# A decoder layer on one core: order of loads and of output products in the mlp stage

## What was changed

SyncE loads all slices of the gate and up weights first and then all slices of the output weight. TensorE makes no output products in slots 0 to 14; after the gate and up products of slot 15 it makes all 16 chunks' output products of the first group. In the last group, tile 14's output products are made in the slots, two slots behind, instead of after slot 127; tile 15's still follow all of them.

```diff
@@ -2195,6 +2195,8 @@
                 cols = slice(n * M // SLICES, (n + 1) * M // SLICES)
                 for dst, src in ((wg, w_gate), (wu, w_up)):
                     sp.dma_start(dst[:, :, cols], src[:, cols].rearrange("(c p) m -> p c m", p=P)).then_inc(gu_in[n], 16)
+            for n in range(SLICES):
+                cols = slice(n * M // SLICES, (n + 1) * M // SLICES)
                 sp.dma_start(wo[:, n * MC // SLICES:(n + 1) * MC // SLICES, :],
                              w_out[cols, :].rearrange("(c p) o -> p c o", p=P)).then_inc(wo_in[n], 16)
             w.load_consts(sp, du, du_bias, ab_bias)
@@ -2263,6 +2265,15 @@
                     last = out_of(g * GT + r, m)
                 last.then_inc(mt_used, 1)
 
+            def out_first(n):
+
+                m = n % MC
+                pe.wait_ge(mt_ready, n + 1)
+                if m == 0:
+                    pe.wait_ge(w.out_copied, LAST * GT)
+                    pe.wait_ge(w.ab_ready, LAST * GT)
+                return out_of(TILES - 2, m)
+
             for n in range(SLOTS):
                 if n == 18:
                     pe.wait_ge(w.consts_in, 48)
@@ -2272,15 +2283,17 @@
                     w.pe_delta(pe, t)
                 gate(n)
                 up(n)
-                if n >= OUT_LAG and n < LAST * MC + OUT_LAG:
+                if n == MC - 1:
+                    for early in range(MC):
+                        out(early)
+                if n >= MC + OUT_LAG and n < LAST * MC + OUT_LAG:
                     out(n - OUT_LAG)
+                if n >= LAST * MC + OUT_LAG:
+                    out_first(n - OUT_LAG)
 
             first, second = TILES - 2, TILES - 1
-            pe.wait_ge(w.out_copied, LAST * GT)
-            pe.wait_ge(w.ab_ready, LAST * GT)
-            for m in range(MC):
-                pe.wait_ge(mt_ready, LAST * MC + m + 1)
-                last = out_of(first, m)
+            for n in range(SLOTS - OUT_LAG, SLOTS):
+                last = out_first(n)
             last.then_inc(last_out, 1)
             pe.wait_ge(silu_ready, SLOTS)
             for m in range(MC):
```

## The computation

```python
g_in, u_in = (mlp_in[..., :H], mlp_in[..., H:])            # H = 512
gate = jnp.einsum('bli,oi->blo', g_in, mlp_in_w[0])        # to M = 2048
up = jnp.einsum('bli,oi->blo', u_in, mlp_in_w[1])
mlp_out = jax.nn.silu(gate) * up
hidden_states = rat_write(hidden_states, mlp_out, mlp_wod_w, mlp_wab_w, mlp_wab_b, mlp_du_w, mlp_du_b)

def rat_write(res, y, wod_w, wab_w, wab_b, du_w, du_b):
    o_d = y @ wod_w.T
    A_B = y @ wab_w.T + wab_b
    out = o_d[..., :H]
    delta_low = o_d[..., H:]
    A_logit = A_B[..., :A_SIZE]
    B_proj = A_B[..., A_SIZE:2 * A_SIZE]
    B_skip = A_B[..., 2 * A_SIZE:]
    delta = jax.nn.softplus(delta_low @ du_w.T + du_b)
    ...
    A_neg = -jax.nn.softplus(A_logit)
    A_bar = jnp.exp(delta * A_neg)
    B_bar = (A_bar - 1.0) / (A_neg - SSM_EPS) * B_proj
    ...
    return (hs * A_full + out * B_full).reshape(b, l, H * C)
...
x = _layernorm(x + _L0_xattn_ref(x, ...), axis=-1)
```

## Where the time went without the edit

| what | us |
|---|---|
| median of 3 runs (lowest, highest) | 2975.82 (2972.36, 2975.92) |
| profiled execution, its time | 2968.95 |
| its span | 2967.2 |
| TensorE busy in the span | 2444.2 |
| gate products, busy / idle before | 249.6 / 27.5 |
| up products, busy / idle before | 244.2 / 25.2, ended by VectorE's e_mt |
| output products of 512 columns, busy / idle before | 263.7 / 0.0 |
| VectorE's product e_mt, busy / idle before | 53.0 / 467.8 |

### One profiled run, no edit

One profiled execution on the slowest core, in us unless ns is written; L12 is line 12 of the kernel. 1 busy time (PEld: TensorE's weight loads), 2 busy tenths in 40 slices (PEclk: granted clock), 3 DMA queues, 4 the chain that ended last, 5 costly groups with the idle time before them and its releaser, 6 DMA issues. The chain is left out here.

```text
span 2967.2 us, 38272 instructions
## 1 busy us (share of the span) xinstructions
PE 2444.2 (82%) x14016; PEld 1562.0 (53%) x14016; DVE 1474.0 (50%) x2749; ACT 1142.5 (39%) x1867; POOL 1121.3 (38%) x735
## 2 busy tenths in 40 slices
PE   5899958888889999656766399999999890599997
PEld 4666635555444444234445277777777660245543
DVE  2455533424345555277776003444444455167775
ACT  1222214444324444235566103232332332277772
POOL 7655300000147878554453001212212125256551
PEclk9999979999979999877877699999999995699998
DMA  5334232122122120224423800221212224844534
GB/s 198 141 115 155 85 140 93 65 87 88 46 69 63 49 67 24 97 80 137 142 94 112 287 15 15 86 89 68 85 71 85 85 85 139 159 93 110 124 95 114
DMA packets 109924, 293.08 MB, mean 99 GB/s; under 512 B 13985, under 2 KB 63649, under 8 KB 86862
## 3 DMA queue, kind: packets, MB, share of 16 engines
q1 hardware_dynamic: 97582, 245.98, 23.1%
q0 software_dynamic: 12192, 45.09, 7.6%
HBM read 219.38 MB, written 92.64 MB: 105 GB/s over the span
## 5 line engine op out<-in xcount | busy, mean ns | idle before, releaser
L1727 POOL TENSOR_TENSOR e_drive<-e_od,e_coef 128x1536 f32<-128x1536 f32 x16 | 68.4, 4276 | 668.7 <-DVE e_coef L1708 668.7
L2350 DVE TENSOR_TENSOR e_mt<-e_up_ps,e_silu 128x256 f32<-128x256 f32 x128 | 53.0, 423 | 467.8 <-issue 165.2
L2235 PE MATMUL e_gate_ps<-e_y,e_wg 128*128 128x256 f32 x1024 | 249.6, 387 | 27.5 <-DMA e_wu<-in_mlp_up 15.3
L2243 PE MATMUL e_up_ps<-e_y,e_wu 128*128 128x256 f32 x1024 | 244.2, 382 | 25.2 <-DVE e_mt L2350 25.2
L2249 PE MATMUL e_out_ps<-e_wo,e_mt 128*128 128x512 f32 x512 | 263.7, 597 | 0.0
L1495 ACT ACTIVATE c_p<-c_s_ps 128x1024 f32<-128x1024 f32 (+1 forms) x160 | 150.2, 939 | 224.0 <-PE c_s_ps L1446 222.1
L2243 PEld LDWEIGHTS e_up_ps<-e_y,e_wu 128*128 128x128 f32 x1024 | 196.2, 192 | 52.8 <-DVE e_mt L2350 25.6
L2235 PEld LDWEIGHTS e_gate_ps<-e_y,e_wg 128*128 128x128 f32 x1024 | 188.5, 194 | 61.3 <-issue 26.3
L1382 POOL TENSOR_TENSOR c_total<-c_total,c_p 128x1024 f32<-128x1024 f32 x96 | 200.0, 2083 | 13.0 <-ACT c_p L1495 4.0
L2301 ACT ACTIVATE e_silu<-e_gate_ps 128x256 f32<-128x256 f32 x128 | 46.3, 383 | 362.0 <-PE e_gate_ps L2235 333.4
L376 PE MATMUL a_fw<-a_xt,a_dft 128*128 128x256 f32 x768 | 170.6, 383 | 13.5 <-ACT a_sq L447 12.8
(11 more groups left out here) (260 smaller groups left out, 5048.7 us busy)
## 6 DMA issues: line engine op xcount, KB each, us to landing
a_xf<-in_x_twice SPq DMA_DIRECT2D x16, 1024.0 KB, 6.1
a_xl<-in_x_twice SPq DMA_DIRECT2D x16, 1024.0 KB, 8.0
h<-a_xn SPq DMA_DIRECT2D x16, 1024.0 KB, 10.8
b_x<-h SPq DMA_DIRECT2D x16, 1024.0 KB, 6.8
d_hs<-h SPq DMA_DIRECT2D x16, 1024.0 KB, 6.6
hs<-d_hs SPq DMA_DIRECT2D x16, 1024.0 KB, 7.7
e_hs<-hs SPq DMA_DIRECT2D x16, 1024.0 KB, 4.9
e_res<-h SPq DMA_DIRECT2D x16, 1024.0 KB, 4.8
```

What stands on the lines that cost most here:

```text
L1727: self.nc.gpsimd.tensor_tensor(out, od, coef, ALU.mult).then_inc(self.drive_ready, 1)
L2235: last = nc.tensor.matmul(gate_ps[n % 2][:, 0:N], wg[:, c, m * P:(m + 1) * P], y[:, g % 2, c, :], start=(c == 0), stop=(c == HC - 1))
L2243: last = nc.tensor.matmul(up_ps[n % 2][:, 0:N], wu[:, c, m * P:(m + 1) * P], y[:, g % 2, HC + c, :], start=(c == 0), stop=(c == HC - 1))
```

## A guess before measuring

The prediction took VectorE, finishing tile 13 before tile 14, to bound the tail; four output products added 4.3 us, slot 18 up to 0.5, and the restart's 3 us met 3 us of slack, giving 2980 us, range 2973 to 2987.

## Timing with the edit

Change in run time: +0.18%.

The changed kernel takes 2976.10 us (12 runs, 2971.75 to 2982.27), the kernel before 2971.76 us (12 runs, 2966.87 to 2975.92). The ratio is 1.0018 with an interval of 1.0011 to 1.0026: 4.3 us slower by the medians, and 3.3 to 7.7 us by the interval; the forecast was about 4.3 us, within 0.2%.

A forecast was written before the change was run, and what follows sets the result against it.

The forecast's parts named there:

- four output products of 1.08 us: Last group, slots 114 and 120 to 122: output products on the path to tile 13's state, 4.3 us later.
- The start brings nothing: Stage start: VectorE's first product waits 54.8 us for constants behind the weights; the new load order leaves TensorE held as long.
- The loss of 0 to 0.5 us at slot 18: Slot 18 meets the first tile's copy without output products in between; 0 to 0.5 us lost up to slot 114.
- The pace in the last group: Last group's slots: ScalarE and VectorE, busy with the state of tiles 12 and 13, set the pace.
- the moved 15 us: Last group: output products moved into fourteen slots, 15 us in all, most of it into waits of TensorE.
- The prediction's 1.08 us for an output product: Last group: length of one tile's output product, taken from 2410.54 less 2409.47.
- VectorE is the limit of the tail: Stage end: VectorE finishes tile 13 before tile 14's biases; its tail up to the ffn stage starts some 4.3 us later.
- TensorE's slow restart: After waiting for tile 14's biases, TensorE runs two output products and the delta product slowly: about 3 us more.
- the slack: Around tile 14's bias copy: 3 us of slack set against the slow restart's about 3 us.
- The forecast of 2980 us: Whole kernel: +4.3 us and up to +0.5 give 2980 us, within 0.2%; chances 0.10 faster, 0.52 same, 0.38 slower.

## Afterwards

### Why the prediction held, and which of its steps missed

The stage works in slots: 16 for each pair of 128-token tiles, 128 in all, and the last 16 belong to tiles 14 and 15. In these last slots the state update of the pair before, tiles 12 and 13, runs beside the products.

**The main cause.** The change slowed the kernel by 4.3 us (ratio 1.0018, 1.0011 to 1.0026) because in the last group the first of the two tiles got four output products of 1.08 us in slots in which TensorE, not ScalarE, set the pace (slots 114 and 120 to 122). These slots lead to the state update of the tile before, and VectorE finishes that tile before it turns to the last two. The sum of the four, 4.3 us, is what slot 123 came later with the last group's part of the change alone (47.58 us from slot 114, against 43.29 before). With these four products moved into slots where TensorE waits, and nothing else altered in the changed kernel, slot 123 came as early as before (43.28 us), and the kernel took 1.0002 of the time of before (0.9993 to 1.0010). The size is less firm than the cause. The last group's part alone took 1.0007 (0.9997 to 1.0018), 1.6 us by the medians, and the first group's part alone 0.5 us by the medians; in single profiles the last group's part cost the stage 2.5 us on the mean, as some of the 4.3 us came back behind slot 123. That forecast and medians both say 4.3 us is in part luck.

**The start brings nothing: right.** The prediction said that the first product on VectorE waits for small constants queued behind all the weights, and that no order of the weights changes that. VectorE waited 54.8 us before and 55.2 us after, TensorE 25.2 and 25.1. With the constants loaded first the wait vanished and the kernel took 0.9909 of its time without the change (0.9888 to 0.9929) and 0.9922 with it (0.9905 to 0.9939); the stretch from the first gate product to slot 114 was 657.77 and 658.25 us, instead of 686.17 before. With the first group's part of the change alone the ratio was 0.9999 (0.9989 to 1.0009). What the new order was to relieve, a wait for weights, is not there behind the first slice; that slice, first in either order, held TensorE 15.3 us before and 16.4 after. The Trainium skill, "DMA: Bandwidth & Descriptors", section "Queues, rings and completion order", says that each DMA engine takes a ring's descriptors in their order; the trace agrees, in that constants queued behind the weights held VectorE 54.8 us and constants queued ahead of them held nobody.

**The loss of 0 to 0.5 us at slot 18: there as a wait, not shown in the time.** The prediction allowed this much where TensorE meets the first tile's copy without output products in between. In all five profiles with the new first group TensorE waited 0.85 or 0.86 us there, in all three with the old one 0.47. But the stretch from gate product 0 to slot 114 differed from before by -0.5 us in one profile and by up to +1.2 in others with the same first group, so a term of 0.4 us is below what one profile shows.

**The pace in the last group: right.** The prediction said that ScalarE and VectorE, busy with the state of the tiles before, set the pace there, so that most of the moved 15 us would fall into waits. From slot 115's gate product to slot 120's it took 26.97 us before and 26.97 after, with five more output products in it. The prediction's 1.08 us for an output product is right, though the two starts from which it took it differ by 1.07. In the stretch just named ScalarE works on tile 12's state; eight slots on it does the same for tile 13, as its timeline of the changed kernel shows behind the silu of slot 123:

```profile
2404.04 0.67 ACT L1681 ACTIVATE e_soft<-e_spin 128x560 f32<-128x560 f32 x1 [5.32 <-DVE e_spin L1653]
2404.72 1.28 ACT L1683 ACT_TABLE_LOAD   x1
2406.02 0.67 ACT L1683 ACTIVATE e_soft<-e_soft 128x560 f32<-128x560 f32 x1
2406.71 1.28 ACT L1689 ACT_TABLE_LOAD   x1
2408.00 0.63 ACT L1689 ACTIVATE e_soft<-e_soft 128x512 f32<-128x512 f32 x1
2408.65 1.28 ACT L2325 ACT_TABLE_LOAD   x1
2409.94 0.20 ACT L2325 ACTIVATE e_std<-e_var 128x1 f32<-128x1 f32 x1
2410.16 1.28 ACT L2314 ACT_TABLE_LOAD   x1
2411.46 0.66 ACT L2314 ACTIVATE e_silu<-e_gate_ps 128x256 f32<-128x256 f32 x2
```

The silu at 2411.46 stands behind 7.4 us of the state's work, 5.1 of them four table loads, and TensorE's next gate product waits for that silu (in the stretch named first, the same work took from 2360.44 to the silu at 2367.85, also 7.4 us). The Trainium skill, "ScalarE: Activation LUTs", section "What ACT_TABLE_LOAD costs", gives about 1.283 us for the load and about 1.38 us of draining besides; the trace agrees on the first (1.28) and shows no room for the second, since the load starts 0.01 us behind the function before it (2404.04 + 0.67 and 2404.72) and the next function starts 1.30 us after the load does. The measurement decides.

**VectorE is the limit of the tail: right for the changed kernel.** The prediction said that VectorE finishes tile 13 before it takes tile 14's biases, and that what delays the one delays the rest. From slot 123 VectorE came to the last group's first tile 42.28 us later before and 42.26 after, and from that tile's delta sum on it took 52.6 us to the end in both. TensorE had the tile's output products done in time and then stood 8.4 us. With VectorE and ScalarE reordered so that they take this tile before they finish the one ahead of it, the changed kernel's stretch from slot 114 to the end fell from 149.70 to 140.47 us, below the 145.08 of before, and the time to a ratio of 0.9991 (0.9981 to 1.0001). So the gain that TensorE had in its slots was there; the order of VectorE's and ScalarE's programs turned it into a wait. In the kernel before the limit was less clear: in two other profiles with that last group VectorE waited 0.3 and 0.6 us for TensorE's output products at this place.

**TensorE's slow restart: the slack right, the cost mis-sized in three of four profiles.** Behind VectorE's copy of tile 14's biases TensorE transposes what was copied (the turn), makes two of tile 15's output products and then the delta product, and VectorE takes that up (the delta sum). The prediction took about 3 us for the restart (two output products and the delta product at half speed) and 3 us of slack against it, so zero. In the profile of the change the slack was 3.04 us and the restart cost 1.71: the turn to the delta product took 4.07 us instead of 2.36, and the delta product itself was at full speed again (1.12 us). From the bias copy to the delta sum that is 1.33 us less than before. The granted clock in those pieces, and in the long stand before them (columns of the table by stretch: busy time of PE, PEld, DVE, ACT, POOL, granted clock, DMA share, GB/s):

```profile
2430.40:2438.90 8.50, 0.08 (x2) 0.01 (x2) 7.90 (x11) 0.69 (x2) 0.00 (x0) 0.80 0.35 123
2438.90:2442.70 3.80, 3.80 (x8) 1.98 (x9) 0.00 (x0) 0.27 (x1) 0.00 (x0) 0.54 0.67 276
2442.70:2450.00 7.30, 7.30 (x27) 3.80 (x26) 2.82 (x12) 5.08 (x6) 0.00 (x0) 1.00 0.39 145
```

With the last group's part alone and with the four products moved the restart cost about 1.3 us; with the change and early constants the delta product was slow too (2.07 us) and the restart cost 3.15 us, as forecast. Beside the 6.89 us of before the term is between -1.7 and +0.1 us, by the run.

**What the prediction did not have.** In the profile of the change slot 120's gate and up products ran slow (2.56 and 3.05 us, where 1.99 and 1.89 are usual) and added 1.7 us on the path. Three other kernels with the same last group did not show it, and one with the old last group did. The sum of that profile, 4.3 for the four products, 1.7 for slot 120 and -1.3 for the restart, gives to 0.1 us the 4.6 us by which its last group was longer. The forecast of 2980 us was also counted from three runs of the kernel before (2975.8); over twelve it was 2971.8, which is why 2980 stands 4 us above the 2976.1 that was measured.

### What to carry to other kernels

Idle time that an engine shows just before a product is no place to put work until it is known slot by slot: here ten products were free in the slots where ScalarE set the pace, and four cost their full length in the slots between. Before making one engine finish sooner, look at what the next engine does first: here TensorE ran ahead and then stood 8.4 us until VectorE's program came to its result. And a stall behind a row of big loads is not yet a stall for them; the row that names what ended it (here that of three constants, 332 KB in all, queued behind the weights) was worth 25 us, the order of the big loads nothing that was measured.

### What the runs showed of the hardware

After waits of nearly the same length the same products of slot 120 ran at different clocks. The tables by stretch of the kernel before (a wait of 2.21 us ahead of it), of the changed kernel (2.05 us) and of the kernel before with early constants (1.91 us), granted clock in the third column from the end:

```profile
2373.72:2377.28 3.56, 3.56 (x17) 3.15 (x18) 2.42 (x3) 0.60 (x2) 3.46 (x2) 1.00 0.00 0
```

```profile
2379.67:2384.90 5.23, 5.23 (x16) 4.32 (x17) 2.42 (x3) 0.60 (x2) 4.99 (x3) 0.67 0.01 3
```

```profile
2349.70:2354.90 5.20, 5.20 (x16) 4.31 (x17) 2.42 (x3) 0.60 (x2) 4.99 (x3) 0.67 0.00 0
```

In the second and third the level of 1.2 GHz held for part of the 16 products and cost 1.7 us; in the kernels with waits of 2.04, 2.05 and 2.52 us there it did not come. What decides it was not found. It is no trait of one order of the work, since it came with the old order and the new, and it moves a stretch like this one by as much as the effects under study. The Trainium skill, "TensorE: Matmul & The Clock Gate", section "What's actually happening", says that the number of slow products at a kernel's start differs from run to run of one kernel; the rows here go with that in part: they show slow products coming and going between kernels whose work in this slot is the same, and each kernel has one profile.
